# Order of the products in one softmax step: both exponentials' products first, then the maxima around the values' product

## The chip, the core and the metric

The kernel runs on one core of a Trainium2 chip. The metric is the device time of one execution in microseconds, the median of a few runs. The engines work side by side, each through its own instruction queue in the order of the program: TensorE (PE in the profile, its weight loads PEld), VectorE (DVE), ScalarE (ACT), GpSimd (POOL), and the DMA queues, most of which SyncE (SP) issues. They wait for each other by semaphores.

## The reference

The model is one stack of four layers on x of shape (2, 1024, 512): a sigmoid attention with 4 heads, a routed feed-forward layer, a multi-query softmax attention with 32 heads of 16 (one key and one value head for all), and the feed-forward layer again. Each layer adds its result to x and starts with a layer norm. The change touches only the third layer. What it computes for each of the two batches is, cut down:

```python
scores = einsum('bqhd,bkd->bhqk', q, k) * 16 ** -0.5
scores = where(pos_k <= pos_q, scores + slopes * (pos_k - pos_q), -1e30)   # ALiBi bias, causal
probs  = softmax(scores, axis=-1)
attn   = einsum('bhqk,bkd->bqhd', probs, v).reshape(B, S, 512)
x      = x + attn @ Wo
```

## The kernel before

The two batches run one after the other. `plan()` writes one list of events for the whole program, and every engine walks that same list and emits its own instructions for each event; so the list's order is each engine's order. Nothing is reordered later.

Most events are *units*. A unit is a piece of work whose products go into one of three PSUM pairs (`pair`, `NPAIR = 3`, two banks of 128 x 512 each), taken in turn: unit k uses pair k mod 3. One engine, ACT or DVE, then takes the result out. Before TensorE starts unit k it waits, in `room(u)`, until the engine that takes unit k-3 has done so. That wait is the only thing that holds TensorE back in most of the stage, and since the wait is in TensorE's queue, all that stands behind it waits too.

The softmax stage of one batch goes over 8 query tiles of 128 (qt), and its steps are made by `softmax_events()`. It needs each score product twice, in two layouts:

- **max** units (queries on the partitions, 2 heads each; 16 per query tile and per 512 keys): two products of up to 512 columns, and on the diagonal four small masking products; DVE reduces the pair to the negated maximum (`tensor_reduce`, line 1197). The width of the product is that of the keys it needs: 512 columns (2 x 512 = 1024 elements for DVE), or fewer for the last part of a query tile (384, 256 or 128 columns; 768, 512 or 256 elements).
- **exp** units (keys on the partitions, two of them for each query tile, half of the heads and key tile): two products of 512 columns (line 973, on the diagonal also lines 978 and 982); ACT takes the exponential of 1024 elements into `pb` (line 798).
- **pv**, not a unit: the product of the exponentials with the values, eight products into `aux` (line 843). It lags two groups behind (`LAG = 2`) and needs no pair.

One pass of the inner loop, here called a *group*, is one (qt, half, key tile): two exps, up to three maxes of a later query tile (`MAX_RATE = 3`), and the pv of two groups ago. There are 72 groups in a batch, numbered 0 to 71. `GROUP_ORDER` gives the order within a group; maxes that are left over after it is used up follow at the end of the group (`ev += ahead`). With three maxes, the units of one group before the change, E for exp and M for max, are

    E1  M1  (pv)  E2  M2  M3

After some pvs, a further unit is put in, just behind the pv: **ot** (turn the result of one half; four products at line 989, then two DVE operations, lines 1215 and 1220), **tt** (turn again; four products, then an ACT copy, line 786), **wo** (the output projection, eight entries at line 999, then a DVE addition to x, line 1225). An **mt** unit (turn the maxima of a query tile; line 963, waiting for that tile's last maximum) stands among the maxes. ACT also copies `aux` out at the end of a half (line 728), behind its pv.

The list that `softmax_events()` gives for a batch has 47 maxes ahead of group 0, and then:

| groups | maxes per group | elements per reduction | further units |
| --- | --- | --- | --- |
| 0 to 10 | 3 | 768 once, else 1024 | mt in 0 and 5; ot in 3, 4, 6, 8; tt in 5, 9; wo in 6, 10 |
| 11 to 16 | 3 | 256 (in 16: two of 1024) | ot in 11, 14; tt in 15; wo and mt in 16 |
| 17 to 21 | 3 | 1024 (in 21: one of 512) | ot in 18 |
| 22 to 26 | 3 | 512 | ot in 22, tt in 23, wo in 24, mt at the end of 26 |
| 27, 28 | 0 and 2 | 1024 | ot in 27 |
| 29 to 34 | 3 | 1024 (in 33: one, in 34: three of 768) | ot in 32, tt in 33, wo in 34 |
| 35 to 38 | 3 | 768 | ot and, at the end, mt in 38 |
| 39 to 42 | 0, 0, 0, 2 | 1024 | |
| 43 to 52 | 3 | 1024 | ot in 44 and 51, tt in 45, wo in 46, mt at the end of 52 |
| 53 to 71 | 0 | | 3 ot, 2 tt, 2 wo, and the `tail` of `plan()` |

From group 53 on (`TAIL_AT = 52`) `plan()` puts the next layer's first steps behind the pvs (norm, turn, logits, outs).

Of the kernel before, what the change touches and what calls it, by code (L numbers as in the profile page):

```python
# [47 lines left out]
MOVE_BEHIND = 4  # L48
TAIL_AT = 52
KEYS_AT = 3  # L50
GROUP_ORDER = ("exp", "max", "pv", "exp", "max")
LAG = 2


# [169 lines left out]
def softmax_events():  # L224
# [22 lines left out]
    for n, (qt, half, kt) in enumerate(groups):  # L247
        ahead = extra[n]
        waiting.append((qt, half, kt))
        exps = [("unit", "exp", qt, half, kt, gp) for gp in range(2)]  # L250
        for what in GROUP_ORDER:
            if what == "exp":
# [1019 lines left out]
```

## Time and profile before

| | |
| --- | --- |
| median of 3 runs | 1137.47 us (1137.2 to 1139.88) |
| the profiled execution | 1142.31 us, its span 1140.6 us |
| PE busy | 978.0 us, 86% of the span |
| PEld busy | 521.9 us, 46% |
| DVE busy | 632.3 us, 55% |
| ACT busy | 455.1 us, 40% |
| POOL busy | 122.1 us, 11% |
| mean granted TensorE clock | 0.857 |

"Busy" is the time in which an engine had an instruction of its own under way. The span goes from the first to the last instruction of the core, and the profiled execution's own time lies 1.7 us above it. Columns of a row of the timeline: start in us from the start of the span, duration in us, engine, line, operation, out<-in, shape, how many instructions in a row, and in brackets how long the engine had been idle before and what ended that.

### The profile page before, as it was taken

The numbers are of one execution on the slowest core, as the hardware profiler recorded it, in microseconds if no ns is written. First come the engines' busy times: TensorE is split into PE (matmuls) and PEld (weight loads), VectorE is DVE, ScalarE is ACT, GpSimd is POOL, SyncE is SP. The second block draws the span as 40 slices with busy tenths as digits, with TensorE's granted clock in tenths as the row PEclk, the third lists the DMA queues.
The fourth block names the chain that finished last, engine by engine and source line by source line (L and its number), as shares of the span: only waits on it lengthen the run. The fifth ranks groups of instructions, "written<-read, shape, count | busy, mean of one in ns | idle before, by whom it ended". The sixth has DMA issues, their size and how long they took to land.

```text
span 1140.6 us, 14705 instructions
## 1 busy us (share of the span) xinstructions
PE 978.0 (86%) x5951; PEld 521.9 (46%) x5951; DVE 632.3 (55%) x965; ACT 455.1 (40%) x548; POOL 122.1 (11%) x165
## 2 busy tenths in 40 slices
PE   3899988898888989898868998899998888989975
PEld 2676744643433333433645674545433333334433
DVE  5523534887485768533344253539874776683323
ACT  2334122034555565556423422210545564656631
POOL 4421201100000000200504102010000000001020
PEclk9889879678999989888887896885899999988886
DMA  8000016140040000002020000442200300000100
GB/s 228 1 1 1 1 22 103 29 73 2 1 72 6 1 2 1 3 6 69 1 74 1 1 1 1 72 77 43 37 1 15 62 2 1 2 3 1 37 1 37
DMA packets 36732, 31.05 MB, mean 27 GB/s; under 512 B 9765, under 2 KB 31281, under 8 KB 36602
## 3 DMA queue, kind: packets, MB, share of 16 engines
q1 hardware_dynamic: 30464, 25.71, 11.9%
q10 hardware_dynamic: 6202, 4.42, 1.5%
q8 instruction: 47, 0.77, 0.3%
q14 instruction: 19, 0.16, 0.0%
HBM read 8.61 MB, written 4.19 MB: 11 GB/s over the span
## 4 chain that ended last, share of the span: by engine, by line
PE 62%; DVE 12%; issue 11%; ACT 10%; POOL 2%; DMA 1%; ACTq 1%; DVEq 0%; POOLq 0%
PE aux L843 12%; PE pair L973 9%; ACT pb L798 8%; PE pair L949 6%; PE pair L888 6%; PE pair L999 6%; PE pair L919 5%; PE aux L829 4%; PE pair L927 3%; DVE xn L1077 2%; DVE nmx L1197 2%; PE pair L897 2%; DVE st L1108 2%; PE pair L989 1%; DVE mx L1197 1%
## 5 line engine op out<-in xcount | busy, mean ns | idle before, releaser
L798 ACT ACTIVATE pb<-pair 128x1024 f32<-128x1024 f32 x288 | 288.9, 1024 | 282.5 <-PE pair L973 161.0
L1197 DVE TENSOR_REDUCE mx<-pair 128x2 f32<-128x1024 f32 (+3 forms) x256 | 249.5, 1020 | 63.3 <-PE pair L955 37.4
L949 PE MATMUL pair<-kst_all,qs 64*128 64x512 f32 (+3 forms) x768 | 178.8, 471 | 11.6 <-DVE nmx L1197 3.8
L973 PE MATMUL pair<-qs,kst_all 64*128 64x512 f32 x576 | 141.6, 506 | 34.8 <-ACT pb L798 33.0
L843 PE MATMUL aux<-pb,vb 128*32 128x512 f32 x1152 | 164.3, 644 | 0.0
L973 PEld LDWEIGHTS pair<-qs,kst_all 64*128 64x128 f32 x576 | 54.8, 195 | 143.0 <-ACT pb L798 69.4
L949 PEld LDWEIGHTS pair<-kst_all,qs 64*128 64x128 f32 x768 | 83.5, 214 | 53.6 <-DVE mx L1197 19.0
L1197 DVE TENSOR_REDUCE nmx<-pair 128x2 f32<-128x256 f32 (+3 forms) x128 | 97.6, 818 | 8.0 <-PE pair L955 6.9
L637 POOL TENSOR_TENSOR rstd<-ve,neghalf 128x4 f32<-128x4 f32 x16 | 16.2, 1014 | 801.5 <-DVE ve L1070 801.5
L888 PE MATMUL pair<-work,xnT 128*128 128x512 f32 (+1 forms) x192 | 79.3, 562 | 3.7 <-DVE work L1116 3.5
L927 PE MATMUL pair<-xnT,wqkv 128*128 128x512 f32 x128 | 71.4, 722 | 4.9 <-ACT xnT L739 4.9
L829 PE MATMUL aux<-work 128*128 128x128 f32 x576 | 69.5, 282 | 4.9 <-issue 4.9
L919 PE MATMUL pair<-wT,h_split 128*128 128x512 f32 x256 | 72.7, 430 | 0.0
L879 PE MATMUL pair<-ident,xn 128*128 128x128 f32 x256 | 42.3, 322 | 34.7 <-DVE xn L1077 34.7
L829 PEld LDWEIGHTS aux<-work 128*128 128x128 f32 x576 | 68.1, 198 | 6.4 <-issue 6.2
L953 PE MATMUL pair<-after_q,place 64*128 64x128 bf16 x512 | 68.1, 263 | 0.0
L999 PE MATMUL pair<-wo,xnT 128*128 128x512 f32 x128 | 63.7, 644 | 1.8 <-ACT xnT L786 1.8
L1077 DVE TENSOR_SCALAR xn<-x,mv,rstd 128x512 f32<-128x512 f32 x64 | 51.8, 871 | 19.0 <-POOL rstd L637 19.0
L739 ACT ACTIVATE xnT<-pair 128x1024 f32<-128x1024 f32 x28 | 28.1, 1024 | 77.4 <-PE pair L879 77.4
L919 PEld LDWEIGHTS pair<-wT,h_split 128*128 128x128 f32 x256 | 49.0, 201 | 17.5 <-issue 8.4
L888 PEld LDWEIGHTS pair<-work,xnT 128*128 128x128 f32 x192 | 39.5, 216 | 37.8 <-issue 30.1
L955 PE MATMUL pair<-after_q,place 64*128 64x64 bf16 x512 | 55.5, 213 | 0.0
(142 smaller groups left out, 942.4 us busy)
## 6 DMA issues: line engine op xcount, KB each, us to landing
qs<-qT_hi SPq DMA_DIRECT2D x128, 64.0 KB, 2.4
x<-in_L_attn_a_x_dram SPq DMA_DIRECT2D x8, 512.0 KB, 3.7
qs<-narrow SPq DMA_DIRECT2D x32, 128.0 KB, 4.7
out_dram<-x SPq DMA_DIRECT2D x8, 512.0 KB, 2.9
qs<-q_early SPq DMA_DIRECT2D x32, 64.0 KB, 2.4
qs<-h_split SPq DMA_DIRECT2D x32, 64.0 KB, 2.4
signs<-in_L_ffn_weight_dram ACTq DMA_DIRECT2D x1, 1024.0 KB, 7.3
wqkv<-in_L_attn_b_Wqkv_dram ACTq DMA_DIRECT2D x8, 128.0 KB, 5.2
```

The source lines that it names most:

```text
L798: eng.activation(pb[:, n % NPB, :, :], bank[:, :, :], ACT.Exp).then_inc(act_took, 1)
L829: mm = eng.matmul(aux[n % 2][:, lo:lo + P], aw[m % 2][:, i, lo:lo + P], va[:, i, h * P:(h + 1) * P], start=(i == 0), stop=(i == t))
L843: mm = eng.matmul(aux[half][j * QR:(j + 1) * QR, :], vb[:, kt, :], pb[:, exp_index[u["k"]] % NPB, i, :], start=(kt == 0), stop=(kt == qt), ...
L888: mm = eng.matmul(bank[:, i - i0, w:CH], xnT[:, h, i * P:(i + 1) * P], qT[:, h, c * CH + w:(c + 1) * CH], start=True, stop=True)
L919: mm = eng.matmul(bank[:, 0, :], h[:, kt, t % TPC * P:(t % TPC + 1) * P], wT[:, kt, :], start=(m == 0), stop=(m == len(parts) - 1))
L927: mm = eng.matmul(bank[:, 0, :], wqkv[:, kt, k * P:(k + 1) * P], xnT[:, kt, c * CH:(c + 1) * CH], start=(kt == 0), stop=(kt == KT - 1))
L949: mm = eng.matmul(bank[:, i, 0:w], qs[mine, qt // 2 % NQS, g, qt % 2 * P:(qt % 2 + 1) * P], kst[qt // 2][mine, c * CH:c * CH + w], start=T ...
L953: eng.matmul(bank[:, i, w - P:w], lower[mine, :], after_q[mine, :], start=False, stop=False)
L973: mm = eng.matmul(bank[:, i, :], kst[qt // 2][mine, kt * P:(kt + 1) * P], qs[mine, qt // 2 % NQS, g:g + GQ, qt % 2 * P:(qt % 2 + 1) * P], ...
L999: mm = eng.matmul(bank[:, 0, :], attT[:, kt * P:(kt + 1) * P], wo[:, kt, :], start=(kt == 0), stop=(kt == KT - 1))
L1077: eng.tensor_scalar(xn[:, t, :], x[:, t, :], mv[:, t, 0:1], rstd[:, t:t + 1], ALU.subtract, ALU.mult).then_inc(xn_ready, 1)
L1197: eng.tensor_reduce(o, bank[:, :, 0:w], AX.X, ALU.max, negate=True).then_inc(dve_took, 1)
```

## The change

It changes one constant, the order in which `softmax_events()` lays out one group.

```diff
 KEYS_AT = 3
-GROUP_ORDER = ("exp", "max", "pv", "exp", "max")
+GROUP_ORDER = ("exp", "exp", "max", "pv", "max")
 LAG = 2
```

With three maxes, the group's order goes from `E1 M1 (pv) E2 M2 M3` to `E1 E2 M1 (pv) M2 M3`; with none, from `E1 (pv) E2` to `E1 E2 (pv)`. No instruction is added or removed. The pairs are dealt out in the order of the units, so the unit that lies three ahead of each changes with it.

## Rows read from the trace of the kernel before

**Rows 1.** Costliest groups of the page: what, count | busy, mean ns | idle before, releaser.
```profile
L798 ACT ACTIVATE pb<-pair 128x1024 f32<-128x1024 f32 x288 | 288.9, 1024 | 282.5 <-PE pair L973 161.0
L1197 DVE TENSOR_REDUCE mx<-pair 128x2 f32<-128x1024 f32 (+3 forms) x256 | 249.5, 1020 | 63.3 <-PE pair L955 37.4
```
**Rows 2.** Timeline, groups 30 and 31 of batch 0, reductions of 1024 elements.
```profile
369.94 10.52 DVE L1197 TENSOR_REDUCE mx<-pair 128x2 f32<-128x1024 f32 x9 [0.80 <-PE pair L949]
...
370.78 0.50 PE L973 MATMUL pair<-qs,kst_all 64*128 64x512 f32 x2 [0.66 <-ACT pb L798]
...
371.22 0.50 PE L949 MATMUL pair<-kst_all,qs 64*128 64x512 f32 x2
...
371.65 1.11 PE L843 MATMUL aux<-pb,vb 128*32 128x512 f32 x8
...
373.22 1.02 ACT L798 ACTIVATE pb<-pair 128x1024 f32<-128x1024 f32 x1 [0.87 <-PE pair L973]
```
**Rows 3.** Timeline, group 43: a max product after idle time, and its reduction.
```profile
419.27 0.50 PE L949 MATMUL pair<-kst_all,qs 64*128 64x512 f32 x2
...
419.81 2.36 DVE L1197 TENSOR_REDUCE mx<-pair 128x2 f32<-128x1024 f32 x2 [0.84 <-PE pair L949]
```
**Rows 4.** Timeline, two reductions of 512, two of 768, and behind an mt.
```profile
341.20 1.34 DVE L1197 TENSOR_REDUCE mx<-pair 128x2 f32<-128x512 f32 x2
...
407.35 1.82 DVE L1197 TENSOR_REDUCE mx<-pair 128x2 f32<-128x768 f32 x2
...
410.30 1.02 ACT L798 ACTIVATE pb<-pair 128x1024 f32<-128x1024 f32 x1 [2.19 <-PE pair L973]
```
**Rows 5.** Timeline, an ot in group 32 and a wo in group 34, batch 0.
```profile
379.71 0.66 PE L989 MATMUL pair<-ident,xnT 128*128 128x128 f32 x4
...
380.41 0.26 DVE L1215 RECIPROCAL rec<-pair 128x16 f32<-128x16 f32 x1
...
380.70 0.42 DVE L1220 TENSOR_TENSOR xnT<-pair,rec 128x256 f32<-128x256 f32 x1
...
381.18 0.19 PEld L949 LDWEIGHTS pair<-kst_all,qs 64*128 64x128 f32 x2 [0.48 <-DVE xnT L1220]
...
387.97 3.86 PE L999 MATMUL pair<-wo,xnT 128*128 128x512 f32 x8
...
391.87 0.69 DVE L1225 TENSOR_TENSOR x<-pair,x 128x512 f32<-128x512 f32 x1 [3.73 <-PE pair L999]
```
**Rows 6.** Timeline, group 13, reductions of 256 elements; last, two exponentials in a row.
```profile
301.61 0.50 PE L973 MATMUL pair<-qs,kst_all 64*128 64x512 f32 x2
...
302.24 1.02 ACT L798 ACTIVATE pb<-pair 128x1024 f32<-128x1024 f32 x1
...
303.31 0.49 PE L973 MATMUL pair<-qs,kst_all 64*128 64x512 f32 x2 [0.80 <-ACT pb L798]
...
414.90 1.94 ACT L798 ACTIVATE pb<-pair 128x1024 f32<-128x1024 f32 x2 [0.66 <-PE pair L973]
```
**Rows 7.** Timeline, batch 1: first exponential of groups 2, 11, 17, 22, 39, 53.
```profile
805.13 1.02 ACT L798 ACTIVATE pb<-pair 128x1024 f32<-128x1024 f32 x1 [0.59 <-PE pair L973]
...
851.67 1.02 ACT L798 ACTIVATE pb<-pair 128x1024 f32<-128x1024 f32 x1 [0.93 <-PE pair L982]
...
878.00 1.03 ACT L798 ACTIVATE pb<-pair 128x1024 f32<-128x1024 f32 x1 [0.83 <-PE pair L973]
...
897.11 1.02 ACT L798 ACTIVATE pb<-pair 128x1024 f32<-128x1024 f32 x1 [0.60 <-PE pair L973]
...
968.83 1.02 ACT L798 ACTIVATE pb<-pair 128x1024 f32<-128x1024 f32 x1 [2.20 <-PE pair L973]
...
1021.82 1.02 ACT L798 ACTIVATE pb<-pair 128x1024 f32<-128x1024 f32 x1 [2.78 <-PE pair L973]
```
**Rows 8.** Windows: busy us of PE, PEld, DVE, ACT, POOL; granted clock; DMA share, GB/s.
```profile
206.00:236.00 30.00, 28.27 (x260) 19.78 (x256) 28.15 (x47) 0.00 (x0) 2.74 (x2) 0.50 0.21 34
...
977.00:1022.00 45.00, 38.84 (x279) 15.40 (x281) 38.73 (x40) 22.35 (x25) 0.00 (x0) 0.95 0.00 1
```

## The prediction, made before the changed kernel ran

> **What bounds the kernel now.** I read the page's costliest groups first, then the timeline of the softmax stage, group by group, then the windows. The change moves only products in that stage, so only there can time come or go. The two costliest groups are the exponentials and the reductions [rows 1]; neither gets cheaper, and the question is what lies between them. The reader should see that the stage has two kinds of groups. Where a reduction has 1024 elements, DVE sets the pace: nine of them run in one unbroken block of 10.52 us [rows 2], so a group with three costs 3.5 us, and over the last full stretch DVE is busy 38.73 of 45 us [rows 8]. Where a reduction has 256 elements, DVE is nearly idle; there TensorE waits 0.80 us at the next E1 for the exponential of E2 [rows 6], and from E2 (301.61) to that E1 (303.31) are 1.70 us, of 3.3 for the group.
>
> **What the change does to the waits.** Unit k waits for unit k-3. Before, in `E1 M1 (pv) E2 M2 M3`, M1 waits for the M2 of the group before, and so its products are ready while DVE still works on M3; E2 waits for the old M3, and E1 for the old E2. After, in `E1 E2 M1 (pv) M2 M3`, E1 waits for the old M1, E2 for the old M2, M1 for the old M3, M2 for E1, M3 for E2. The one that matters is M1. It can start only once DVE has ended its last reduction, and then DVE has nothing: no filled maximum is left. Behind M1 stands the pv, and M2 comes only after that.
>
> **Price in a plain group of 1024.** Count from T, the end of M3's reduction. TensorE wakes 0.06 later (the end of line 1220 at 380.70 + 0.42, the load at 381.18 [rows 5]). From the start of a max product out of an idle engine to its reduction are 0.54 (419.27 to 419.81 [rows 3]), from its start to the pv 0.43 (371.22 to 371.65 [rows 2]). From a pv's start to the take-out of what stands behind it are 1.57 (371.65 to 373.22 [rows 2]), of which 1.03 is the pv itself and 0.54 the next unit. So M1's reduction starts at T + 0.60 and ends about T + 1.83, and M2's can start at 0.06 + 0.43 + 1.57 = T + 2.06: a second bubble of 0.23. M2 and M3 run on in 2.36 [rows 3]. A group takes 4.42 where it took 3.5 to 3.8. ACT doesn't come in: E1 and E2 are filled before M1 and done by about T + 0.6, and M2 and M3, which wait for them, start later.
>
> With the same sum: three of 768, 2.06 + 1.82 = 3.88; of 512, 2.06 + 1.34 = 3.40 [rows 4]. (On the diagonal masking products are in it; I leave the same 2.06, which is on the low side.) An **ot** behind the pv puts 0.70 from its start to line 1215 and 0.71 to the end of line 1220 [rows 5] in place of the 0.54: 0.87 more, 5.29 for 1024 and 4.27 for 512. A **tt** has the same four transposes: about 0.6, so 5.02 and 4.00. A **wo** is taken 3.90 after its start, for 0.69 [rows 5]: M2 at 0.49 + 1.03 + 3.90 + 0.71 = 6.13, and 8.49, 7.95 (768) and 7.47 (512).
>
> **Price where the reductions are short.** At 256 elements the chain is another: M3 waits for E2's exponential. E1's fill (0.54, as above), two exponentials in a row (1.94 [rows 6]), the wake (0.06) and M3's own 0.3 make about 2.85, against 3.3. With an ot 3.4, with the tt 3.6, the group with wo and mt 7.4.
>
> **Groups without a maximum.** ACT bounds them with two exponentials, 1.94 [rows 6], in either order. What is saved is a pause at the first of them after an mt, where E2 stood behind the pv: 0.3 to 0.5 each.
>
> **The sum for one batch**, by the stretches of rows 7, before and after:
> - groups 0 and 1 have no pv; TensorE's clock is at its lower level ahead of them [rows 8], so M1's exposed fill is nearer 0.9. Less what they wait for anyway: +1.2.
> - groups 2 to 10: 851.67 - 805.13 = 46.54 [rows 7]. After: two plain ones, 8.84; three with ot, 15.87; tt with mt, 6.1; wo with ot, 9.2; tt, 5.02; wo, 8.49: 53.5, so +7.0.
> - groups 11 to 16: 26.33 [rows 7]; after 3.4 + 2 x 2.85 + 3.4 + 3.6 + 7.4 = 23.5, so -2.8.
> - groups 17 to 21: 19.11 [rows 7]; after 3 x 4.42 + 5.29 + 3.9 = 22.4, so +3.3.
> - groups 22 to 38: 71.72 [rows 7]. After: 22 to 26 with 4.27 + 4.00 + 7.47 + 2 x 3.40 and 1.13 behind the mt (the last reduction ends at 407.35 + 1.82 = 409.17, the next exponential starts at 410.30 [rows 4]), 23.7; 27 and 28, 4.9; 29 to 34 with 3 x 4.42 + 5.29 + 4.7 + 7.95 = 31.2; 35 to 38 with 3 x 3.88 + 4.75 + 1.13 = 17.5. Together 77.3, so +5.6.
> - groups 39 to 52: 52.99 [rows 7]. After: 8.2 for the first four; six plain ones, 26.5; two with ot, 10.6; tt, 5.0; wo, 8.5; behind the mt, 1.1: 59.9, so +6.9.
> - from 53 on: -0.4. There TensorE's queue is full of the next layer's steps behind each pv; it holds the same work in the same order but for one exp, and the pv's exponentials are two groups old in both. ACT stays ahead. If that cover were gone, a wait for one exponential (1.02 [rows 6]) would come in some of the 19 groups.
>
> That is 1.2 + 7.0 - 2.8 + 3.3 + 5.6 + 6.9 - 0.4 = +20.8, and twice for two batches +41.6, rounded to +42 on the profiled execution's 1142.3, of which 1140.6 is span. The median of the runs is 1137.5, 4.8 below; the difference is of waits in the stage and I carry it over whole: 1137.5 + 42 = about 1180. A single stretch may be off by 1.4 against its neighbour, since E1 now runs further ahead of DVE than before; in the sum that cancels.
>
> Everything else that moves: the copy of `aux` on ACT (line 728) and the ACT take-outs of tt now stand behind both exponentials instead of between them. The copy's pv is then nearly over, so ACT waits less, and who waits for the copy is a pv of the next half, a group away. The mt's DMAs go out as late as the mt; its tile's exps are four groups away (`LEAD`), some 14 us, which covers it. The loads of the stacks on SP wait for exps of an old tile and are needed a tile later; nothing shows a wait for them. I cost these at nothing; they would show as TensorE waiting for a DMA.
>
> The bounds of the least certain term, the bubble: at least the wake and fill, 0.60, with M2's part gone (if the pv ended sooner), and at most 0.83 plus a mask's time. Over some 36 groups of 768 or 1024 and two batches the lower end takes 0.23 x 72 = 17 away, giving 1163; masks in the diagonal groups, about 0.2 in 12 of them, add 5.
>
> TensorE's load of M1 started at the very moment of the release, not before it (381.18, with line 1220 ended at 381.12 [rows 5]). The Trainium skill, "TensorE: Matmul & The Clock Gate", section "Architectural detail: the array is 16× 32×32, not 1× 128×128", says that the queue can pull weight loads ahead of matmuls under way; if it did so past this wait, the fill would be 0.1 shorter and the sum some 7 us less. The trace speaks against it here.
>
> **Rivals.**
> 1. *The clock falls.* With the bubbles, TensorE has more pauses in the wide groups. In the stretch of maxes alone ahead of group 0, with PE shown busy 28.27 of 30 us, the granted clock was 0.50, the level of 1.2 GHz, while in the mixed groups it was 0.95, that of 2.4 [rows 8]. If half of the wide groups (36 in all) fell to the lower level, the pv would cost about 1 more and the fills 0.3 to 0.5 more, 1.5 a group: 2 x 18 x 1.5 = +54 on top of 1180, about 1234; a quarter of them, 1207. Against it: the exps and the pv, which are dense, are all still there. The same page of the Trainium skill, section "What's actually happening", has it that activity is what releases the throttle, which speaks for this rival.
> 2. *The bubble is half covered*, because many groups before were not at DVE's pace (the ones with wo, tt and the diagonal's exps wait for TensorE anyway). Then the loss is about +20: 1158.
> 3. *Faster.* What is gained in the narrow and empty groups stays, and the wide ones lose nothing. The mechanism: M1's products would be in place before DVE ends M3, as before. It decides at that one point, whether M1 starts before or after the old M3 is taken. Then per batch -2.8 in groups 11 to 16, about -1.5 at 27 and 39 to 42, -0.4 at the end and -0.3 at the starts: -5, in all 1127.5. For it: the 0.80 wait at E1 [rows 6] really goes. Against it: the order of the pairs allows no early M1.
> 4. *No change*: gains in the narrow groups equal a small loss in the wide ones. That the event list ignores the change is excluded by the loop itself.
>
> **Chances.** Forecast 0.72, half covered 0.11, the clock 0.09, faster 0.05, no change 0.03. The range takes in the lower bound and the half-covered case and part of the clock's: 1158 to 1206. About 0.3% (3.4 us) is what can be told from no change; faster by more 0.05, within it 0.03, slower 0.92.
>
> **What would show it.** In the wide groups: DVE in blocks of one and two reductions rather than nine, idle about 0.6 before M1 and 0.2 before M2, released by PE; at line 949 TensorE's waits for DVE line 1197 grow, those at line 973 for ACT line 798 shrink. Exponentials come in pairs of 1.94 or so. In groups 11 to 16 a group of 2.85. Stretch 39 to 52 near 60 us, 2 to 10 near 53. The prediction is wrong if DVE's long blocks stay, if the clock is below 0.9 in these stretches, or if the time is lost from group 53 on.

## The result and the profile after

The changed kernel takes 1212.16 us (median of 4 runs, 1204.59 to 1216.6), the kernel before 1137.68 (4 runs): a ratio of 1.064, with a 95% interval of 1.059 to 1.070. The forecast had the sign and more than half of the size, 1180, with a range up to 1206; the measured time lies above the range. The profiled execution took 1211.94, which lies in the middle of the runs; its span is 1210.2. The profiled execution of the kernel before was a slightly slow one (1142.31 for a median of 1137.68, its upper clock level written as 0.95), so stretches set against it come out a little too good for the other kernels.

The costliest groups of the page after, as in [rows 1] (busy, mean ns | idle before, releaser), and the same for line 949:

```profile
L798 ACT ACTIVATE pb<-pair 128x1024 f32<-128x1024 f32 x288 | 283.9, 1025 | 342.7 <-PE pair L973 199.3
L1197 DVE TENSOR_REDUCE mx<-pair 128x2 f32<-128x1024 f32 (+3 forms) x256 | 254.9, 1021 | 111.9 <-PE pair L949 62.3
L949 PE MATMUL pair<-kst_all,qs 64*128 64x512 f32 (+3 forms) x768 | 185.3, 505 | 39.4 <-DVE mx L1197 29.8
```

The work is the same, the idle time in front of it is not: DVE now stands idle 111.9 us before the reductions of `mx`, where it was 63.3, and ACT 342.7 before the exponentials, where it was 282.5 [rows 1]. TensorE in turn waits 29.8 us at line 949 for the reductions (0.7 before) and 30.2 at line 973, where it no longer waits for the exponentials (33.0 before): the two engines now wait for each other in turn.

A plain group of 1024 elements, group 30 of batch 0, in the timeline after (start, duration, engine, line, operation, tiles, shape, count [idle before <- releaser]). It answers to [rows 2]:

```profile
389.25 2.36 DVE L1197 TENSOR_REDUCE mx<-pair 128x2 f32<-128x1024 f32 x2 [0.20 <-PE pair L949]
...
389.72 1.02 ACT L798 ACTIVATE pb<-pair 128x1024 f32<-128x1024 f32 x1 [1.21 <-PE pair L973]
...
390.53 0.49 PE L973 MATMUL pair<-qs,kst_all 64*128 64x512 f32 x2 [0.85 <-DVE mx L1197]
...
391.67 0.51 PE L949 MATMUL pair<-kst_all,qs 64*128 64x512 f32 x2 [0.64 <-DVE mx L1197]
...
392.10 1.07 PE L843 MATMUL aux<-pb,vb 128*32 128x512 f32 x8
392.21 1.23 DVE L1197 TENSOR_REDUCE mx<-pair 128x2 f32<-128x1024 f32 x1 [0.60 <-PE pair L949]
393.10 0.73 PE L949 MATMUL pair<-kst_all,qs 64*128 64x512 f32 x4
...
393.64 2.36 DVE L1197 TENSOR_REDUCE mx<-pair 128x2 f32<-128x1024 f32 x2 [0.20 <-PE pair L949]
...
394.11 1.02 ACT L798 ACTIVATE pb<-pair 128x1024 f32<-128x1024 f32 x1 [2.01 <-PE pair L973]
```

Read it from the first reduction on. M3 ends at 391.61, M1's products start 0.06 later, its reduction at 392.21 after 0.60 of idle DVE; then comes the pv, and M2's reduction starts at 393.64 after another 0.20. From E1 to E1 (389.72 to 394.11) the group takes 4.39. In place of one block of nine reductions there are blocks of one and of two. TensorE waits twice, 0.85 at E2 for the old M2 and 0.64 at M1 for the old M3: 1.49 of 4.39 us.

The same group in batch 1, in the same trace:

```profile
977.69 0.51 PE L949 MATMUL pair<-kst_all,qs 64*128 64x512 f32 x2 [0.63 <-DVE mx L1197]
978.13 1.73 PE L843 MATMUL aux<-pb,vb 128*32 128x512 f32 x8
978.24 1.23 DVE L1197 TENSOR_REDUCE mx<-pair 128x2 f32<-128x1024 f32 x1 [0.60 <-PE pair L949]
979.79 1.22 PE L949 MATMUL pair<-kst_all,qs 64*128 64x512 f32 x4
980.62 2.36 DVE L1197 TENSOR_REDUCE mx<-pair 128x2 f32<-128x1024 f32 x2 [1.16 <-PE pair L949]
```

The waits in front of M1 are the same and the pv has become 1.73 long instead of 1.07, the two max products behind it 1.22 instead of 0.73. So DVE's second pause is 1.16 instead of 0.20, and from E1 to E1 the group takes 5.73. Nothing in the kernel differs between the two places; TensorE's clock does: it is at 1.00 when M1's products start and falls to 0.50 at 978.39, inside the pv. A group further on lies wholly at the lower level. Its pv takes 1.93, and the first pause has grown too, from 0.60 to 0.89; the last row is the windows view of that time (busy us of PE, PEld, DVE, ACT, POOL, granted clock, DMA):

```profile
994.00 1.93 PE L843 MATMUL aux<-pb,vb 128*32 128x512 f32 x8
994.11 1.23 DVE L1197 TENSOR_REDUCE mx<-pair 128x2 f32<-128x1024 f32 x1 [0.89 <-PE pair L949]
...
992.00:1006.00 14.00, 13.22 (x47) 5.00 (x48) 5.49 (x6) 4.42 (x5) 0.00 (x0) 0.51 0.01 1
```

The windows view of batch 1, in the stretches of [rows 7], for groups 2 to 10, 11 to 16, 17 to 21, 22 to 38, 39 to 52:

```profile
834.03:891.95 57.92, 47.94 (x275) 18.73 (x275) 36.71 (x40) 22.35 (x25) 0.00 (x0) 0.88 0.03 5
891.95:916.49 24.54, 23.09 (x205) 11.04 (x205) 10.98 (x27) 12.83 (x14) 0.00 (x0) 1.00 0.01 2
916.49:942.18 25.69, 20.36 (x106) 7.45 (x106) 18.88 (x18) 11.32 (x12) 0.00 (x0) 0.77 0.54 84
942.18:1027.82 85.64, 73.54 (x490) 30.42 (x490) 49.90 (x65) 36.55 (x39) 0.00 (x0) 0.85 0.01 1
1027.82:1094.90 67.08, 53.99 (x335) 19.91 (x333) 40.94 (x42) 29.49 (x31) 0.00 (x0) 0.87 0.00 1
```

Only the stretch of the narrow groups (11 to 16) keeps the upper level throughout, and it is the one that got faster, 24.54 for 26.33 [rows 7]. In the others the clock is between 0.77 and 0.88: part of their time is at 1.2 GHz. Batch 0 shows the same, a little weaker: its groups 2 to 52 take 256.45 us at a clock of 0.91, for 219.76 before. Before, the stage from group 39 on stood at 0.95 throughout [rows 8]. (The upper level, 2.4 GHz, is written as 0.95 in the profiled execution of before and as 1.00 in the others; a pv takes 1.09 to 1.11 there and 1.06 or 1.07 here.)

| groups, batch 1 | before | forecast | after |
| --- | --- | --- | --- |
| 2 to 10 | 46.54 | 53.5 | 57.92 |
| 11 to 16 | 26.33 | 23.5 | 24.54 |
| 17 to 21 | 19.11 | 22.4 | 25.69 |
| 22 to 38 | 71.72 | 77.3 | 85.64 |
| 39 to 52 | 52.99 | 59.9 | 67.08 |
| sum | 216.69 | 236.6 | 260.87 |

### The profile page after: what moved, and what is told of

It reads as the page before. It is cut to its first block, busy times and chain, and to the rows that moved or that the text cites. A ratio compares the mean times of both kernels' runs of the same rounds, so it can differ in the third digit from the quotient of the medians.

```text
span 1210.2 us, 14705 instructions
## 1 busy us (share of the span) xinstructions
PE 1012.2 (84%) x5951; PEld 533.4 (44%) x5951; DVE 636.6 (53%) x965; ACT 452.7 (37%) x548; POOL 122.1 (10%) x165
## 3 DMA queue, kind: packets, MB, share of 16 engines
q10 hardware_dynamic: 6202, 4.42, 1.4%
## 4 chain that ended last, share of the span: by engine, by line
PE 59%; DVE 24%; issue 10%; ACT 3%; POOL 2%; ACTq 1%; DMA 1%; POOLq 0%; DVEq 0%
PE aux L843 13%; DVE mx L1197 12%; PE pair L949 9%; PE pair L999 5%; PE pair L888 5%; PE pair L919 4%; PE aux L829 4%; PE pair L973 4%; DVE nmx L1197 4%; PE pair L927 2%; PE pair L897 2%; DVE xn L1077 2%; PE pair L989 2%; PE pair L879 1%; DVE st L1108 1%
## 5 line engine op out<-in xcount | busy, mean ns | idle before, releaser
L798 ACT ACTIVATE pb<-pair 128x1024 f32<-128x1024 f32 x288 | 283.9, 1025 | 342.7 <-PE pair L973 199.3
L1197 DVE TENSOR_REDUCE mx<-pair 128x2 f32<-128x1024 f32 (+3 forms) x256 | 254.9, 1021 | 111.9 <-PE pair L949 62.3
L949 PE MATMUL pair<-kst_all,qs 64*128 64x512 f32 (+3 forms) x768 | 185.3, 505 | 39.4 <-DVE mx L1197 29.8
L843 PE MATMUL aux<-pb,vb 128*32 128x512 f32 x1152 | 175.8, 688 | 0.0
L973 PE MATMUL pair<-qs,kst_all 64*128 64x512 f32 x576 | 143.2, 521 | 38.6 <-DVE mx L1197 30.2
L973 PEld LDWEIGHTS pair<-qs,kst_all 64*128 64x128 f32 x576 | 57.4, 205 | 109.3 <-DVE mx L1197 54.4
L888 PE MATMUL pair<-work,xnT 128*128 128x512 f32 (+1 forms) x192 | 76.4, 545 | 3.8 <-DVE work L1116 3.5
L927 PE MATMUL pair<-xnT,wqkv 128*128 128x512 f32 x128 | 68.4, 695 | 4.9 <-ACT xnT L739 4.9
```

What stands on the lines that cost most here:

```text
L798: eng.activation(pb[:, n % NPB, :, :], bank[:, :, :], ACT.Exp).then_inc(act_took, 1)
L843: mm = eng.matmul(aux[half][j * QR:(j + 1) * QR, :], vb[:, kt, :], pb[:, exp_index[u["k"]] % NPB, i, :], start=(kt == 0), stop=(kt == qt), ...
L888: mm = eng.matmul(bank[:, i - i0, w:CH], xnT[:, h, i * P:(i + 1) * P], qT[:, h, c * CH + w:(c + 1) * CH], start=True, stop=True)
L927: mm = eng.matmul(bank[:, 0, :], wqkv[:, kt, k * P:(k + 1) * P], xnT[:, kt, c * CH:(c + 1) * CH], start=(kt == 0), stop=(kt == KT - 1))
L949: mm = eng.matmul(bank[:, i, 0:w], qs[mine, qt // 2 % NQS, g, qt % 2 * P:(qt % 2 + 1) * P], kst[qt // 2][mine, c * CH:c * CH + w], start=T ...
L973: mm = eng.matmul(bank[:, i, :], kst[qt // 2][mine, kt * P:(kt + 1) * P], qs[mine, qt // 2 % NQS, g:g + GQ, qt % 2 * P:(qt % 2 + 1) * P], ...
```

## The experiments

Two theories to begin with. **A**: the loss is DVE's pauses in the wide groups, about 42 us, and a clock that falls in the same groups because TensorE pauses there, the rest of the 74.5. **B**: a good part comes from elsewhere (the groups with the next layer's steps), or the pauses were simply priced too low and the clock is an accompaniment that costs nothing, since DVE sets the pace.

### Where the loss is: one half of the groups at a time

The loop takes one of two orders, by the widest maximum of the group; one of them is the old order and the other the new (cut: the lines that define the two).

```diff
-        for what in GROUP_ORDER:
+        widest = max([min(CH, (u[2] + 1) * P - u[3] * CH) for u in ahead if u[1] == "max"], default=0)
+        for what in WIDE_ORDER if widest > 2 * P else NARROW_ORDER:
```

The new order for the wide groups alone, `wide_only`:

> The new order only in groups that have a maximum wider than 256 columns (0 to 10, 16 to 21, 28 to 38, 42 to 52); all others keep the order of before. Theory A (the loss is DVE's pause in front of M1 in the wide groups, and TensorE's clock that falls in these same groups): all of the loss is here, and what the narrow and empty groups gain is missing: 1212 + 10 = about 1222, 1212 to 1232. Theory B (a part of the loss comes from the other groups, above all from group 53 on, where the next layer's steps stand behind the pv): clearly under the changed kernel, 1200 or less.

Measured: 1221.83 us (1219.03 to 1225.44), a ratio of 1.076 to the kernel before, interval 1.072 to 1.079. And the new order for the others alone, `narrow_only`:

> The other half: the new order only in groups whose maxima are at most 256 columns wide or that have none (11 to 15, 22 to 27, 39 to 41, 53 to 71); the wide groups keep the order of before. Theory A: faster than before, by the stretches of the two traces: 11 to 16 -1.8 a batch, 39 to 42 -0.2 to -1.6, 53 to 71 -2.0 to -3.2, 22 to 28 about -1: in all about -10, 1127 (1123 to 1132). Theory B: at or above before, 1138 or more.

Measured: 1121.69 us (1118.09 to 1126.81), ratio 0.988, interval 0.983 to 0.992. The two halves, +85.7 and -14.4 against the 1136.1 that the kernel before took beside them, add up to +71, the whole change to within the spread. All of the loss is in the wide groups, and the rest of the change is a gain. B's first form falls. The gain is larger than the 10 expected, and the time lies just below the expected 1123 to 1132.

### Is the clock a cost of its own: the same products twice

```diff
+                    for _ in range((0, 1)[gp]):
+                        for i, mine in enumerate(HEADS):
+                            eng.matmul(bank[:, i, :], kst[qt // 2][mine, kt * P:(kt + 1) * P],
+                                       qs[mine, qt // 2 % NQS, g:g + GQ, qt % 2 * P:(qt % 2 + 1) * P],
+                                       start=True, stop=True)
                     for i, mine in enumerate(HEADS):
                         mm = eng.matmul(bank[:, i, :], kst[qt // 2][mine, kt * P:(kt + 1) * P],
```

This only adds work to TensorE: the products of E2 are computed twice into the same pair. In the changed kernel, `after_fill`:

> The changed kernel, and the two products of every second exp unit of a group (E2) are computed twice into the same pair, the result being the same. TensorE works some 0.2 us more per group at a time at which it would otherwise wait for M3's reduction, so at the upper clock it is hidden in the wide groups. Theory A (the fallen clock is a cost of its own, about 32 of the 74 us, and it falls because TensorE does less there): the clock in the wide stretches rises from 0.82 towards 1.00 and the time falls to 1180 to 1198. Theory B' (the clock has no part in it, the pauses alone are underestimated): the time stays at 1212 or rises by what the products take in groups without slack, 1212 to 1222. Should the clock not rise with so small an addition, the time stays too, and only the clock row tells the two apart.

Measured: 1194.23 us (1190.46 to 1198.76), ratio 1.051, interval 1.047 to 1.056: 18 us *faster* than the changed kernel, which does less work (16 by each one's distance to the kernel before beside it). The clock rose with it: over groups 2 to 52 of batch 1 it is 0.98, for 0.87 in the changed kernel, and the stage takes 245.0 us for 260.9. The control, the same in the kernel before, `before_fill`:

> Control: the same doubled products of E2 in the kernel before. There the clock in the softmax stage is at its upper level already, so there is nothing to win; E2 stands right behind the pv, on the way to the next E1 in the narrow groups. Both theories: 1138 to 1147.

Measured: 1159.24 us (1154.94 to 1166.18), ratio 1.021, interval 1.016 to 1.026. That is 23 slower, above the expected 1138 to 1147. The addition is a cost where the clock is up already, and a gain where it was not. B's second form falls too. The miss in the control has its own lesson: over groups 2 to 52 of batch 1 the stage took 226.2 instead of 216.7 us, wide groups included. TensorE had much less room in the wide groups of the kernel before than "DVE sets the pace" suggests: the plain groups 30 and 31 of batch 0 went from 3.51 and 3.61 us to 3.70 and 3.73 by the added products, so the two engines are nearly tied there.

Then only where TensorE pauses anyway, `after_fill_wide` (the loop above runs only in groups 0 to 10, 16 to 21, 29 to 38 and 43 to 52):

> The changed kernel with the products of E2 computed twice only in the groups with three wide maxima (0 to 10, 16 to 21, 29 to 38, 43 to 52), where TensorE has a pause in front of M1 anyway. If the loss of the changed kernel is DVE's pauses (42 by the sum before the run) and the fallen clock and nothing else, this leaves the pauses alone: 1178 to 1190, under the 1194 of the doubling in every group. Rival (a part of the loss is neither): 1195 or more.

Measured: 1183.17 us (1182.33 to 1193.72), ratio 1.045, interval 1.037 to 1.054, to 1135.19 for the kernel before beside it: 48 us above. The windows of batch 1 in this kernel, the same five stretches:

```profile
820.35:874.99 54.64, 46.10 (x293) 18.30 (x293) 36.69 (x40) 22.48 (x26) 0.00 (x0) 0.97 0.02 4
874.99:899.71 24.72, 23.26 (x207) 11.22 (x207) 10.99 (x27) 12.83 (x14) 0.00 (x0) 1.00 0.01 2
899.71:922.23 22.52, 17.24 (x116) 6.36 (x116) 18.35 (x18) 11.45 (x12) 0.00 (x0) 1.00 0.58 90
922.23:1001.67 79.44, 67.08 (x510) 28.43 (x510) 50.20 (x65) 37.05 (x39) 0.00 (x0) 0.98 0.02 3
1001.67:1065.24 63.57, 51.73 (x355) 19.51 (x353) 40.82 (x41) 29.94 (x31) 0.00 (x0) 0.95 0.01 1
```

The clock is at 0.95 to 1.00, and 22.52 stand where the forecast had 22.4, 54.64 for 53.5, 79.44 for 77.3, 63.57 for 59.9. With 24.72 for 23.5 that is 244.9 for a forecast of 236.6, in each batch.

Part of these 8.3 us is clock that is still lost. It falls in a few groups of each batch even here: from E1 to E1, groups 9, 33 and 45 take 6.54, 6.42 and 6.31 us (5.03 or 5.04 at the upper level, in after_fill2 below), groups 39 and 40 2.83 and 2.37 (1.82 and 1.84 in the changed kernel, at the upper level there). Without that the stage would take about 239.2, an estimate from these groups. So 1183 for the whole kernel is near the forecast 1180 partly by luck: some 11 us of clock are still in it, and between the profiled executions some 13 were gained outside groups 2 to 52, where the forecast had +2.

DVE's pauses are still there; the last row shows it, group 30 in this kernel's timeline:

```profile
955.35 0.50 PE L975 MATMUL pair<-qs,kst_all 64*128 64x512 f32 x2 [0.86 <-DVE mx L1203]
955.68 0.40 PE L979 MATMUL pair<-qs,kst_all 64*128 64x512 f32 x2
...
956.48 0.50 PE L949 MATMUL pair<-kst_all,qs 64*128 64x512 f32 x2 [0.40 <-DVE mx L1203]
956.91 1.06 PE L843 MATMUL aux<-pb,vb 128*32 128x512 f32 x8
957.02 1.23 DVE L1203 TENSOR_REDUCE mx<-pair 128x2 f32<-128x1024 f32 x1 [0.59 <-PE pair L949]
```

The doubled products (line 975) shorten TensorE's wait in front of M1 from 0.63 to 0.40, and DVE's pause stays at 0.59. More of it, `after_fill2` (E1's products twice, E2's three times, everywhere):

> The changed kernel with the products of E1 computed twice and those of E2 three times. Theory A with the clock as a threshold of work: the doubling of E2 alone has already brought the wide stretches to the upper clock (no lower level in 17 to 21, 29 to 34, 43 to 52), so more work wins nothing there and costs where TensorE is on the path: 1200 to 1230. If the clock was still being paid for in these groups without being seen, it falls below 1190.

Measured: 1208.05 us (1200.11 to 1217.18), ratio 1.065, interval 1.057 to 1.072, 14 above after_fill. With the clock up, further work only costs. Little of it is in groups 2 to 52 (247.4 us in batch 1, for 245.0); most comes from group 53 on (75.2 for 65.6).

### Two pauses or one: the values' product in front of M1

```diff
-GROUP_ORDER = ("exp", "exp", "max", "pv", "max")
+GROUP_ORDER = ("exp", "exp", "pv", "max", "max")
```

> Order E1 E2 (pv) M1 M2 M3: both exps still first, but the values' product in front of M1 instead of between M1 and M2. M1 still waits for the old M3. Theory A (two pauses of DVE in a wide group, 0.60 for M1's wake and fill and 0.2 more because the pv lies between M1 and M2, and a clock that falls for TensorE's pause in front of M1): the second pause goes, a plain group of 1024 takes 0.60 + 3.49 = 4.1 instead of 4.4, some 0.3 less in about 37 groups of each batch, -22; and the pv now runs while DVE works on the old M3, so that TensorE's pause in front of M1 is short and the clock stays up: up to -18 more, as with the doubled products. Together 1170 to 1195. Rival (M1's wait is the whole of it, what stands behind M1 doesn't matter): 1205 to 1215.

Measured: 1210.02 us, ratio 1.066, interval 1.058 to 1.074; three of the four runs took 1202.51 to 1213.25, the fourth 1230.31. No gain that could be told from the changed kernel: the expectation was wrong. Group 19's end and group 20 in its timeline:

```profile
339.56 0.49 PE L973 MATMUL pair<-qs,kst_all 64*128 64x512 f32 x2 [0.63 <-DVE mx L1197]
...
339.98 1.07 PE L843 MATMUL aux<-pb,vb 128*32 128x512 f32 x8
...
340.98 0.96 PE L949 MATMUL pair<-kst_all,qs 64*128 64x512 f32 x6
341.52 2.36 DVE L1197 TENSOR_REDUCE mx<-pair 128x2 f32<-128x1024 f32 x2 [0.89 <-PE pair L949]
```

The second pause is gone, as expected, but the first has grown from 0.60 to 0.89. I had left out that E2 itself waits for the old M2. From there E2 takes 0.42 and the pv 1.00, while DVE has one reduction left, 1.23 less the wake: the pv ends 0.35 after M3 does. Between the old M2 and M2's own products lie E2, a pv and M1 in either order, and a plain group takes 4.37 (338.97 to 343.34 from E1 to E1), as in the changed kernel. Nor did the clock stay up: it is 0.91 over groups 2 to 52 of batch 0 and 0.93 in batch 1. Doubling E2's products here:

> The same with the products of E2 computed twice. If the order alone holds the clock up, the doubling has nothing to win and costs what it cost in the kernel before, 10 to 25: 1185 to 1210, above pv_first. If the clock still falls in the wide groups of pv_first, the doubling wins as it did in the changed kernel: below pv_first.

Measured: 1242.19 us (1236.29 to 1244.8), ratio 1.094, interval 1.088 to 1.099, 32 above pv_first, more than the 10 to 25 that the doubling was to cost at most. In this order E2 lies on the chain that DVE waits for, so its doubling is paid in the wide groups: a plain one takes 4.61 us at the upper level, for 4.38. By an estimate of 0.23 in 36 groups of two batches that is 17 of the 32; how the rest divides was not measured.

This run also limits what the doubling shows. The clock was low in pv_first, and by the expectation the doubling should then have won. It didn't raise the clock: 0.93 and 0.91 over groups 2 to 52 of the two batches, for 0.91 and 0.93. More work on TensorE is not enough by itself; it helped where it went into a pause without making the group longer.

### What turns the sign: shorter reductions

Every reduction goes over at most the last 256 columns. The kernel leaves out the maxima over the other columns, so this is a test and not a version to use; all products are still made. (With the first 256 columns instead, some exponentials come out not finite; those two kernels, before_short and after_short, have no time.)

```diff
-                    eng.tensor_reduce(o, bank[:, :, 0:w], AX.X, ALU.max, negate=True).then_inc(dve_took, 1)
+                    eng.tensor_reduce(o, bank[:, :, max(w - 2 * P, 0):w], AX.X, ALU.max, negate=True).then_inc(dve_took, 1)
```

In the kernel before:

> The kernel before, with every reduction of a maximum over at most the last 256 columns of its products; the maxima over the other columns are left out. All products are still made. It takes DVE off the path: at most 0.68 a reduction instead of 1.23. Theory A: the wide groups then go at the pace of the narrow ones, where E1 waits for the exponential of E2, about 3.3 instead of 3.5 to 3.8: 1110 to 1125.

Measured: 1105.88 us (1102.39 to 1108.49), ratio 0.974, interval 0.969 to 0.980, below the expected 1110 to 1125. In the changed kernel:

> The changed kernel with the same shortened reductions. Theory A (it is the length of the reductions that turns the new order into a loss, since only then is DVE the one that a late M1 holds up): the sign turns, and the new order is faster than the old one with the same reductions, by 2 to 3.5%: 1080 to 1100, with the clock at its upper level in most of the groups 2 to 52. Rival (the width of the products on TensorE, or the new order's lower density on TensorE, decides): it stays slower than before_short2, above 1130.

Measured: 1098.11 us (1096.29 to 1101.3), ratio 0.967, interval 0.962 to 0.972. With short reductions the new order is 0.7% faster by the medians instead of 6.4% slower. The two intervals to the kernel before overlap, but all four runs of one lie below all four of the other, taken side by side: the loss is gone, and a small gain is likely. The expected 2 to 3.5% did not come. The two kernels' windows over groups 2 to 52 of batch 1, the first of before_short2, the second of after_short2:

```profile
775.00:981.80 206.80, 180.19 (x1413) 75.57 (x1415) 104.75 (x186) 113.45 (x122) 0.00 (x0) 1.00 0.10 15
```

```profile
771.90:977.70 205.80, 191.34 (x1409) 78.35 (x1407) 102.94 (x186) 109.95 (x121) 0.00 (x0) 0.98 0.09 15
```

Both take 206 us. In the new order DVE's pause in front of M1 has not gone. The end of group 32 and M1 of group 33 of batch 0, in after_short2:

```profile
371.02 1.28 DVE L1197 TENSOR_REDUCE mx<-pair 128x2 f32<-128x512 f32 x2
...
372.35 0.50 PE L949 MATMUL pair<-kst_all,qs 64*128 64x512 f32 x2
...
372.90 0.69 DVE L1197 TENSOR_REDUCE mx<-pair 128x2 f32<-128x512 f32 x1 [0.60 <-PE pair L949]
```

M1 still starts 0.05 after M3's reduction ends, and the forecast's own sum for a group with a pv, 2.06 up to M2 and two reductions (now 1.28), gives 3.34 us; the plain groups 30 and 31 take 3.24 and 3.31. In the old order they take 3.27 and 3.37, there because E1 waits for the exponential of E2 (37.5 us at line 973 over the whole kernel). So the two orders are level by two different waits: in the new one a plain group costs 2.06 plus two reductions, and that is a loss only when the reductions are long.

The clock stays up, at 0.99 and 0.98 in the two batches, though the products are the same as in the changed kernel. TensorE's own pauses are what has changed: for the reductions of `mx` it waits 4.8 us at line 973, where it was 30.2, and not at all at line 949, where it was 29.8. So it is not the new order as such that lowers the clock, but the pauses that the long reductions make in it.

### A version that beats both

`narrow_two`: the new order where no maximum is wider than 256 columns, and in the two groups with only two maxima (cut: `widest` and the two orders, as in narrow_only).

```diff
+        full = len([u for u in ahead if u[1] == "max"]) == MAX_RATE
+        for what in WIDE_ORDER if full and widest > 2 * P else NARROW_ORDER:
```

> As narrow_only, and the new order also in the two groups of a batch that have only two maxima (28 and 42), although these are wide. In them DVE has no work left over when they begin, so M1's exposed fill should cost nothing. Theory A: 1118 to 1123, the same as narrow_only within what can be told. If any wide maximum in the new order costs 0.8, it is 3 above it, 1125.

Measured: 1117.03 us (1114.01 to 1118.61), ratio 0.984, interval 0.979 to 0.988. It leaves nothing out and beats both kernels, the one before by 1.6%; the time lies 1 us below the expected 1118 to 1123. Against narrow_only (0.988, 0.983 to 0.992) the difference can't be told. Its window over the same groups shows the clock up:

```profile
787.30:1000.10 212.80, 190.37 (x1409) 79.10 (x1409) 154.28 (x187) 112.50 (x121) 0.00 (x0) 0.99 0.08 13
```

## Why the prediction was wrong, step by step

- *M1 waits for the old M3, and DVE has nothing then.* Right, and so was its price: wake 0.06, idle 0.60, second pause 0.20 for 0.23, 2.36 for the last two, 4.39 for a forecast 4.42.
- *Narrow groups 2.85.* Right for the plain ones: in the profiled execution groups 12 and 13 take 2.78 each. The stretch takes 24.5 for a forecast 23.5, above all by group 11, with its ot, which takes 4.74 for 3.4. Groups 39 to 42, the first three without a maximum, take 8.2 together, as forecast.
- *The sum of the pauses, +42.* Right for the stage, within 3 us a batch. With the clock that after_fill_wide still loses taken off, groups 2 to 52 come to about 239.2 for a forecast 236.6. The largest miss is behind an mt: group 52 takes 7.35 for 5.5 and group 38 6.92 for 5.9, at the upper level. That the whole of after_fill_wide (1183) lay so near 1180 was luck in part, as said there.
- *The clock.* This is the step that failed. The sum took TensorE's products at the upper level throughout, and the fall of the clock stood only as a rival, at 0.09, with "the exps and the pv, which are dense, are all still there" against it. It fell, to 0.77 to 0.88 in the four wide stretches of batch 1, and the forecast's own sign of being wrong, a clock below 0.9 there, came. Over both batches about a quarter of the time of the wide stretches was at the lower level, for which the rival gave 27 us and 1207. It came on top of the pauses, not in their place. What it cost can be told in two ways. The doubled products gave 29 us back, the difference of 1212.16 and 1183.17 (26 by each one's distance to the kernel before beside it), but did not stop all of it. Against the 239.2 of the stage at the upper level, the changed kernel took 256.45 and 260.87 in its two batches: 39 us of clock, by this estimate. With 42 of pauses, less some 11 of gains outside groups 2 to 52, that makes the 70 us between the two profiled executions. The profile before had a row that could have warned: ahead of group 0, where DVE sets the pace (busy 28.15 of 30 us), the clock is 0.50 although PE is shown busy 28.27 [rows 8]. The rival quoted it, and it was given 0.09. The Trainium skill, "TensorE: Matmul & The Clock Gate", section "What's actually happening", says that activity is what releases the throttle. The traces here agree in after_fill, where products that compute nothing new took the clock from 0.87 to 0.98 and 18 us came back; in pv_first_fill added products did not raise it.
- *The half-covered case, faster, and no change* fell: all of DVE's pauses are exposed, and the lower level leaves more of them, not fewer.
- *From group 53 on, -0.4.* Too small: narrow_only gains 14, and the second exponential ahead of the steps of the next layer is worth more than I gave it. The two halves of the first experiment show it, both with the upper level written as 1.00: from the first exponential of group 53 to the last one's end, wide_only (the old order there) takes 75.3 and 66.9 us in the two batches, narrow_only 73.8 and 64.0. For the sign it did not matter.

What stays open: what decides in which groups the clock falls, and why added products raised it in one order and not in the other. The two batches run the same program, and the same group 30 is at the upper level in one and partly at the lower in the other.

## What to carry to other kernels

With units in three buffers dealt in turn, write down for every unit which unit lies three ahead, and ask whether an order makes the first product for the slowest consumer wait for that consumer's last one; two consumers want to alternate where both are near the bound, and may be grouped where one has slack. If an order leaves TensorE pausing where it was dense, price the products at both clock levels and let the lower one into the range, not only into a rival. Doubling a product inside the pause is a cheap test of whether the clock is being paid for, as long as that product is not on the chain that the slower engine waits for; there, as in pv_first_fill, it only costs. And when a total agrees with a forecast, compare the stretches too before calling the sum right.

## What was not expected of the hardware

Work that computes nothing new made the kernel faster, 1212 to 1194 in all groups and to 1183 where TensorE pauses anyway, with the granted clock at 0.95 to 1.00 in the wide stretches of batch 1 in place of 0.77 to 0.88; in the kernel before, where the clock was up, it cost 23. At the lower level a pv took 1.93 instead of 1.07, and in the group where the clock fell inside it 1.73, with 1.22 instead of 0.73 for the two max products behind. This reached the time although DVE, whose own instructions kept their 1.23 and 2.36, was the engine that the group waited for.
